# A feature-interaction kernel: turned rows in four loads, the tail in two, Scalar issuing loads of chunks 1 to 5, and idle products around chunk 0

## The diff under test

- The turned rows of a chunk come in four loads of 32 partitions instead of two of 128 partitions, with the same 128 KB.
- The tail of `items` (the rows after the first 108) comes in two loads in the front part (instead of four) and one in the back part (instead of none). The front part has six loads, the back part four; 127 rows are used instead of 128.
- ScalarE's queue issues the back and turned loads of chunks 1 to 5, each two chunks ahead of its own work; Sync issues the front loads and stores of these chunks and all loads from chunk 6 on. In chunk 0 the two share the loads as before.
- `diagonal` writes its 40 fields in two instructions (32 and 8) instead of one; the order of the fields in the second layer is another, and the host orders the weights to match.
- Ten 128x128 fp32 products, whose results nobody reads, run on TensorE before chunk 0 and ten after it, the latter once ScalarE has copied chunk 0's sums.

The host's index tables and two renamed indices are left out below.

```diff
@@ -53,32 +53,30 @@
 STORES = 2
 
 
-A, B, C = (0, 1, 4, 14), (0, 2, 9, 17), (0, 5, 16)
+A, B, C, T = (0, 1, 4, 14), (0, 2, 9, 17), (0, 5, 16), 6
 TAIL = 3 * CIRCLE
-SIXTH = CIRCLE // 6
-SHARED = 4
+TAIL_ROWS = CIRCLE // 2
+QUADS = TAIL + TAIL_ROWS + 1
+SHARED = 3
 REPEATED = (CIRCLE, CIRCLE, 0, 1, 0, 0)
 FRONT = (
     (0, CIRCLE, 0, 2, CIRCLE_AT + A[0], A[1] - A[0]),
     REPEATED,
     (CIRCLE, CIRCLE, 1, 2, CIRCLE_AT + C[0], C[1] - C[0]),
     (2 * CIRCLE, CIRCLE, 0, 2, CIRCLE_AT + B[0], B[1] - B[0]),
-    (TAIL, SIXTH, 0, 4, CIRCLE_AT, SIXTH),
-    (TAIL + SIXTH, SIXTH, 0, 4, CIRCLE_AT + 2 * SIXTH, SIXTH),
-    (TAIL + 2 * SIXTH, SIXTH, 0, 4, CIRCLE_AT + 4 * SIXTH, SIXTH),
-    (TAIL + 3 * SIXTH, 2, 0, 4, 0, 1),
+    (TAIL, TAIL_ROWS, 0, 2, CIRCLE_AT, T),
+    (TAIL + TAIL_ROWS, 1, 0, 4, 0, 1),
 )
 
 
-TURNED_AT = (2 * PACK, 0)
-J_ROWS = tuple(range(TURNED_AT[0], TURNED_AT[0] + ROWS)) + tuple(range(2 * PACK))
-ONES = J_ROWS.index(FILL)
-J_FIELDS = tuple(j for j in range(J) if j != ONES)
+TURN_STEP = CIRCLE_AT + CIRCLE - ROWS
+J_FIELDS = tuple(j for j in range(J) if j != FILL)
 
 BACK = (
     (0, CIRCLE, 2, 2, CIRCLE_AT + A[2], A[3] - A[2]),
     (CIRCLE, CIRCLE, 3, 1, CIRCLE_AT + C[2], 0),
     (2 * CIRCLE, CIRCLE, 2, 2, CIRCLE_AT + B[2], B[3] - B[2]),
+    (TAIL, TAIL_ROWS, 2, 2, CIRCLE_AT + TAIL_ROWS, T),
 )
 
 
@@ -107,6 +105,9 @@
 W1_PIECES = 8
 W1_AFTER = range(1, 5)
 MLP_AFTER = 5
+
+
+BY_SCALAR = range(1, 6)
 DENSE_ROWS = 32
 
 
@@ -280,6 +281,24 @@
                     steps = [[0, CIRCLE // LAST], [COLS, LAST], [1, COLS]]
                 eng.dma_start(dst, bass.AP(scratch.tensor, at + row * COLS, steps)).then_inc(done[slot], 16)
 
+        def wait_for_rows(eng, c):
+            h = span_of(c)
+            eng.wait_ge(*stored_before[c])
+            if h is not None:
+                eng.wait_ge(small_stored, 16 * CHUNKS * (h + 1))
+            if c >= SLOTS:
+                eng.wait_ge(pairs_done, 3 * (c - SLOTS + 1))
+
+        def load_turned(eng, c):
+            slot = c % SLOTS
+            if c >= SLOTS:
+                eng.wait_ge(turned_done, c - SLOTS + 1)
+            for r in range(STRIPS):
+                eng.dma_start(turn_in[r * ROWS:(r + 1) * ROWS, slot],
+                              bass.AP(scratch.tensor, c * S_ROWS * COLS + r * P,
+                                      [[COLS, ROWS], [TURN_STEP * COLS, 2], [1, P]])
+                              ).then_inc(turned_loaded[slot], 16)
+
         @block.sync
         def _(sp):
             def store_part(c, lo, hi, row):
@@ -300,27 +319,12 @@
                     store_part(c, 1, 1 + AGAIN, AGAIN_AT)
 
             def load(c):
-                h = span_of(c)
-                sp.wait_ge(*stored_before[c])
-                if h is not None:
-                    sp.wait_ge(small_stored, 16 * CHUNKS * (h + 1))
-                if c >= SLOTS:
-                    sp.wait_ge(pairs_done, 3 * (c - SLOTS + 1))
+                wait_for_rows(sp, c)
                 load_parts(sp, c, FRONT[0:SHARED] if c == 0 else FRONT, front_loaded)
 
             def load_rest(c):
                 load_parts(sp, c, BACK[0:1] if c == 0 else BACK, back_loaded)
-                load_turned(c)
-
-            def load_turned(c):
-                slot = c % SLOTS
-                if c >= SLOTS:
-                    sp.wait_ge(turned_done, c - SLOTS + 1)
-                for n in range(2):
-                    at = (c * S_ROWS + TURNED_AT[n]) * COLS
-                    sp.dma_start(turn_in[:, slot, n, :],
-                                 bass.AP(scratch.tensor, at, [[P, STRIPS], [COLS, ROWS], [1, P]])
-                                 ).then_inc(turned_loaded[slot], 16)
+                load_turned(sp, c)
 
             def load_ids(h):
                 if h >= 2:
@@ -364,7 +368,8 @@
                 load(c)
                 if c in STORES_AHEAD:
                     store(c + 1)
-                load_rest(c)
+                if c not in BY_SCALAR:
+                    load_rest(c)
                 if c in LOAD_IDS:
                     load_ids(LOAD_IDS[c])
                 if c in W1_AFTER:
@@ -423,6 +428,11 @@
                 act.wait_ge(*stored_before[0])
                 load_parts(act, 0, FRONT[SHARED:], front_loaded)
                 load_parts(act, 0, BACK[1:], back_loaded)
+
+            def load_rest(c):
+                wait_for_rows(act, c)
+                load_parts(act, c, BACK, back_loaded)
+                load_turned(act, c)
 
             def store_small(h):
                 act.wait_ge(small_ready, groups_up_to(h))
@@ -506,6 +516,7 @@
             share_load()
             copy_dense(1)
             store_small(0)
+            load_rest(1)
             for c in range(ALL):
                 k, s = divmod(c, CHUNKS)
                 if c in STORED_IN:
@@ -525,6 +536,8 @@
                 if k >= 1 and s == 3:
                     relu_hid2(k - 1)
                 copy_x1(c)
+                if c + 2 in BY_SCALAR:
+                    load_rest(c + 2)
                 if k >= 1 and s == 3:
                     copy_score(k - 1)
             for r in range(0, BANKS, 2):
@@ -553,13 +566,14 @@
                     dve.wait_ge(*back_before[c])
                 at, count = ((0, 2), (2, 2), (4, 3))[n]
                 for x in range(count):
-                    last = nc.vector.tensor_tensor(by_block(pairs[:, buf, at + x, :]), by_strip(items[:, slot, FACTOR[n], :]),
-                                                   by_strip(items[:, slot, x, :]), ALU.mult)
+                    last = nc.vector.tensor_tensor(by_block(pairs[0:QUADS, buf, at + x, :]),
+                                                   by_strip(items[0:QUADS, slot, FACTOR[n], :]),
+                                                   by_strip(items[0:QUADS, slot, x, :]), ALU.mult)
                 last.then_inc(pairs_done, 1)
 
             def turn(c):
                 slot = c % SLOTS
-                dve.wait_ge(turned_loaded[slot], 32 * (c // SLOTS + 1))
+                dve.wait_ge(turned_loaded[slot], 16 * STRIPS * (c // SLOTS + 1))
                 if c >= 1:
                     dve.wait_ge(diag_done, c)
                 nc.vector.transpose(turned[:].rearrange("p q (n i) -> p n q i", n=2),
@@ -569,11 +583,13 @@
                 dve.wait_ge(turned_done, c + 1)
                 if c >= SPREADS:
                     dve.wait_ge(gram_done, BANKS * (c - SPREADS + 1))
-                nc.vector.tensor_tensor(
-                    spread_e[:, c % SPREADS],
-                    turned[:, :, 0:J, None].to_broadcast([P, BLOCKS, J, SB]),
-                    consts_sb[:, None, None, C_MASK:C_EYE].to_broadcast([P, BLOCKS, J, SB]),
-                    ALU.mult).then_inc(diag_done, 1)
+                for lo, hi, at in ((0, ROWS, 0), (ROWS, J, 2 * ROWS - TURN_STEP)):
+                    last = nc.vector.tensor_tensor(
+                        spread_e[:, c % SPREADS, :, lo:hi, :],
+                        turned[:, :, at:at + hi - lo, None].to_broadcast([P, BLOCKS, hi - lo, SB]),
+                        consts_sb[:, None, None, C_MASK:C_EYE].to_broadcast([P, BLOCKS, hi - lo, SB]),
+                        ALU.mult)
+                last.then_inc(diag_done, 1)
 
             def small_rests(n, step):
                 lo, hi = first_slot[n * GROUP], first_slot[(n + 1) * GROUP]
@@ -682,6 +698,10 @@
                     nc.tensor.matmul(gram_ps[m][:], wtd_strips_sb[rows, :], dense_sb[rows, half * 512:half * 512 + 512],
                                      start=True, stop=True).then_inc(dense_done, 1)
 
+            def keep_busy(count):
+                for n in range(count):
+                    nc.tensor.matmul(x1_ps[:, 0:P], wtd_strips_sb[:], wtd_strips_sb[:], start=True, stop=True)
+
             def spread_ids(n):
                 h, f = GROUPS_OF[n]
                 for x in range(GROUP):
@@ -713,14 +733,14 @@
                 elif g in FIRST_GROUP[2:]:
                     pe.wait_ge(pairs_done, 3 * c + FIRST_GROUP.index(g, 1))
                 for q in range(BLOCKS):
-                    mm = nc.tensor.matmul(x1_block(q), pairs[:, c % 2, 1 + g, q * P:(q + 1) * P], w0[:, g, :],
+                    mm = nc.tensor.matmul(x1_block(q), pairs[0:QUADS, c % 2, 1 + g, q * P:(q + 1) * P], w0[0:QUADS, g, :],
                                           start=(g == 0 and q % 2 == 0), stop=ends, skip_group_check=True)
                 if ends:
                     mm.then_inc(x1_done, 2)
 
             def sum_squares(c):
                 for q in (0, 2, 1, 3):
-                    rows = slice(q // 2 * HALF, q // 2 * HALF + HALF)
+                    rows = slice(q // 2 * HALF, min(q // 2 * HALF + HALF, QUADS))
                     mm = nc.tensor.matmul(x1_block(q), pairs[rows, c % 2, 0, q * P:(q + 1) * P], ws[rows, :],
                                           start=False, stop=(c + 1 < ALL), skip_group_check=True)
                     if q % 2 == 1 and c + 1 < ALL:
@@ -809,6 +829,7 @@
```

(19 more changed lines are left out.)

## What the kernel has to compute

```python
# e: (1024, 39, 16), row ids[:, f] of table f
x = e
for W in (W0, W1):                        # (128, 39*39), (128, 128*39)
    inter = (x[:, :, None, :] * e[:, None, :, :]).reshape(B, last * 39, 16)
    x = einsum('bid,hi->bhd', inter, W)   # (B, 128, 16)
    outs.append(x.sum(axis=-1))
h = concatenate(outs + [dense_ctx], axis=1)   # (B, 272)
h = relu(h @ W_top1 + b_top1)             # 512
h = relu(h @ W_top2 + b_top2)             # 256
y = h @ W_top3                            # 1
```

## The kernel as it stood

| what | us |
|---|---|
| median of 3 runs | 411.12 |
| lowest, highest | 407.69, 411.15 |
| the profiled execution, its time | 410.99 |
| the profiled execution, its span | 408.9 |
| TensorE busy | 374.6 |
| GpSimd busy | 273.0 |
| VectorE busy | 217.1 |
| ScalarE busy | 91.1 |

### One profiled run, no edit

The page is one execution under the profiler, slowest core; times in us unless marked ns, Lnnn a source line. Parts: engine busy times, 40 slices in busy tenths (PEclk is TensorE's granted clock), DMA queues, the critical chain, the costliest instruction groups (busy, mean ns, idle before and its releaser), DMA issues.

```text
span 408.9 us, 10259 instructions
## 1 busy us (share of the span) xinstructions
PE 374.6 (92%) x4272; PEld 356.8 (87%) x4272; DVE 217.1 (53%) x376; ACT 91.1 (22%) x224; POOL 273.0 (67%) x270
## 2 busy tenths in 40 slices
PE   1658599799989999899999999999999999999987
PEld 1428489789989999899999999999999999999976
DVE  2955596686694864845265516560657064455000
ACT  6240002210222101321042104210331033202312
POOL 5777777787777777777777777777777777600000
PEclk9999769989989999899999999999999999999999
DMA  7866787786646662366666666666554455541000
GB/s 238 216 122 125 173 201 183 168 222 148 163 94 162 161 150 57 49 162 161 143 140 136 135 144 138 146 145 129 123 117 102 74 132 118 115 114 45 2 2 0
DMA packets 102493, 52.67 MB, mean 129 GB/s; under 512 B 71952, under 2 KB 84752, under 8 KB 102384
## 3 DMA queue, kind: packets, MB, share of 16 engines
q1 hardware_dynamic: 86270, 48.99, 48.3%
q0 software_dynamic: 8448, 2.18, 6.0%
q10 hardware_dynamic: 7730, 0.86, 1.5%
HBM read 48.04 MB, written 3.95 MB: 127 GB/s over the span
## 4 chain that ended last, share of the span: by engine, by line
PE 78%; DMA 8%; SPq 5%; POOL 4%; issue 2%; DVE 2%; ACT 0%; DVEq 0%
PE x_ps L716 38%; PE misc_ps L752 17%; PE gram_ps L737 8%; DMA scratch<-emb 5%; PE x_ps L724 4%; POOL emb L394 4%; SPq L281 4%; PE misc_ps L768 4%; PE hot_bank L702 2%; PE misc_ps L761 2%; PE misc_ps L760 2%; DMA emb<-table_dram,rows_sb 1%; DMA turn_in<-scratch 1%; DVE pairs L556 1%; PE misc_ps L775 1%
## 5 line engine op out<-in xcount | busy, mean ns | idle before, releaser
L394 POOL DMA_INDIRECT emb<-table_dram,rows_sb x264 | 271.8, 1030 | 80.3 <-issue 78.2
L716 PE MATMUL x_ps<-w,pairs 128*128 128x128 f32 x1536 | 197.2, 286 | 13.1 <-DVE pairs L556 13.1
L556 DVE TENSOR_TENSOR pairs<-items 128x512 f32<-128x512 f32 x224 | 140.8, 682 | 119.9 <-PE x_ps L724 81.7
L716 PEld LDWEIGHTS x_ps<-w,pairs 128*128 128x128 f32 x1536 | 186.1, 200 | 16.2 <-DVE pairs L556 7.8
L752 PE MATMUL misc_ps<-gram,w_sb 128*128 128x128 f32 x624 | 71.1, 275 | 1.1 <-DVE gram L623 1.1
L752 PEld LDWEIGHTS misc_ps<-gram,w_sb 128*128 128x128 f32 x624 | 70.3, 192 | 1.2 <-issue 1.2
L450 ACT COPY gram<-gram_ps 128x320 f32<-128x320 f32 x126 | 45.6, 453 | 41.0 <-PE misc_ps L761 23.7
L440 ACT COPY x_sb<-x_ps 128x512 f32<-128x512 f32 x32 | 18.7, 585 | 144.3 <-PE x_ps L724 125.9
L600 DVE TENSOR_TENSOR hot<-ids_f,row_numbers 125x1280 bf16<-125x1280 f16 (+1 forms) x56 | 38.7, 752 | 0.6 <-DMA row_numbers<-numbers_dram 0.6
L737 PE MATMUL gram_ps<-spread_e,x_sb 32*128 32x80 f32 x1024 | 36.3, 278 | 0.7 <-ACT x_sb L440 0.7
L737 PEld LDWEIGHTS gram_ps<-spread_e,x_sb 32*128 32x128 f32 x1024 | 31.5, 186 | 4.6 <-ACT x_sb L440 0.9
(11 more groups left out here) (41 smaller groups left out, 104.2 us busy)
## 6 DMA issues: line engine op xcount, KB each, us to landing
items<-scratch SPq DMA_DIRECT2D x159, 144.0 KB
items<-scratch SPq DMA_DIRECT2D x63, 72.0 KB
items<-scratch SPq DMA_DIRECT2D x93, 48.0 KB
emb<-table_dram,rows_sb POOLq DMA_INDIRECT x264, 6.7
turn_in<-scratch SPq DMA_DIRECT2D x64, 64.0 KB
w_sb<-w_dram SPq DMA_DIRECT2D x7, 320.0 KB
scratch<-emb SPq DMA_DIRECT2D x32, 40.0 KB
scratch<-emb SPq DMA_DIRECT2D x15, 80.0 KB
```

Source lines behind the costliest of these rows:

```text
L394: pool.indirect_dma_start(out=emb[:, e, g, :], out_offset=None, in_=table, in_offset=bass.IndirectOffsetOnAxis(ap=rows_sb[:, c, g:g + 1], ...
L556: last = nc.vector.tensor_tensor(by_block(pairs[:, buf, at + x, :]), by_strip(items[:, slot, FACTOR[n], :]), by_strip(items[:, slot, x, :] ...
L716: mm = nc.tensor.matmul(x1_block(q), pairs[:, c % 2, 1 + g, q * P:(q + 1) * P], w0[:, g, :], start=(g == 0 and q % 2 == 0), stop=ends, ski ...
```

## Timing with the edit

New time over old: 1.0102, so slower.

The changed kernel took 414.06 us (median of 8 runs, 412.97 to 416.26) beside 408.92 us for the kernel before (8 runs, 407.69 to 411.79): a ratio of 1.0102, 95% interval 1.0067 to 1.0137, so about 1% slower. The profiled execution took 414.05 us, with a span of 412.3 us and a mean granted clock of 0.979 (0.971 before). TensorE ran at a better clock and still ended later.

The account below looks back on a forecast made before the run. Load waits and a lower clock were taken to bound TensorE until chunk 5, then its own work. Entering chunk 5 some 5 to 7 us earlier, capped near 4.7, gave 411.1 - 4.6 = 406.5 us, range 402.8 to 410.6.

Parts of the forecast that it names:

- Rows about 4 us earlier by chunk 4: Loads of the early chunks: Scalar issuing beside Sync and two fewer tail loads per store bring rows about 4 us earlier.
- Two fewer tail loads ahead of each store: Front loads of the early chunks: counted with Scalar's issuing in the rows arriving about 4 us earlier, no size alone.
- The idle products give back 3.3 us in chunks 0 and 1: TensorE's first two chunks: a fuller clock saves 2 us in chunk 0 and 1.3 us in chunk 1.
- A cap of 4.7 us on the gain: Last chunks: GpSimd gathers until 356.5 us, leaving about 5 us slack, so the gain stops near 4.7 us.
- The way to the other side: Chunks 1 to 5: delayed front loads and stores outweigh the clock gain, late turned rows slip; about 413 us, chance 0.09.
- the three additional issues per chunk: Chunks 1 to 5: extra load issues that, with concurrent queues, could delay Sync's front loads and stores; no separate size.

## Afterwards

### Why the prediction was wrong

The prediction was 406.5 us, a gain of 4.6 us, with 9% for a loss of over 1%. It started from 411.1 us, where eight runs of the kernel before gave 408.92. The kernel became 1.0% slower. **The main cause is that Scalar issues the back and turned loads of chunks 1 to 5 beside Sync's front loads and stores.** Put back to Sync, with all else changed, the kernel takes 407.78 us instead of 414.06; added alone to the kernel before, it makes 419.02 us of 409.55.

- **Rows about 4 us earlier by chunk 4, since Scalar issues the later loads beside Sync: this step failed.** The later loads were issued earlier (turned rows of chunk 4 from 70.24 us on instead of 72.46), but the front rows and the next stores came later. Chunk 1's front rows took 9.34 us from issue to first use, 7.36 before and 5.71 with Sync issuing all. That alone cost little, since chunk 1's last pairs ended at 50.24 us (50.53 before); the wait for the stores is what cost time. Each chunk's loads wait for its own store, and this store is issued while the chunk ahead is being loaded. In one queue the store stands ahead of that chunk's back loads; in two it shares the DMA engines with them. In a kernel that held Scalar's loads until the next store had landed, chunk 2's store landed 3.1 us after its issue; with Scalar's loads beside it, in the same kernel otherwise, after 6.5 us. The time from one chunk's front loads to the next (the step) rose from 9.74 to 10.55 us, 2.4 us over three chunks, instead of falling; chunk 4's front loads were issued at 67.91 us instead of 64.83. The prediction said that "both queues share the same DMA engines", and gave it no price. The Trainium skill, DMA: Bandwidth & Descriptors, "Issuing engines are not separate DMA queues", states that transfers started by Scalar and Sync run on the same 16 DMA engines and interleave, and that a second issuer saves only the time to issue, usually small beside the transfer. The runs are in line with one set of engines: over 40 us they moved 170 GB/s with two issuers and 189 with one. The issue time was not small here: Sync was spared 2.5 us (1.35 + 1.12) for chunk 1 and 4.1 to 4.5 us for each of chunks 2 to 4, by the kernel before. It spent all of that and more waiting for stores: 6.1, 5.7 and 5.5 us for those of chunks 2 to 4, where it had waited 0.7, 0.2 and 0.6.
- **A second loss was not seen at all.** A store of small embeddings that chunk 5 waits for comes after chunk 4's loads in Scalar's program: issued at 72.27 us instead of 68.19, it held chunk 5's loads until 81.00 us (74.98 before). With this store moved ahead the kernel took 412.61 us, a ratio of 1.0048 instead of 1.0102; this part is the smaller one, and the two intervals (up to 1.0075 and from 1.0067) overlap slightly; the second layer first started 2.0 us earlier by it, of 4.9 us lost.
- **Two fewer tail loads ahead of each store help: right as far as the layout as a whole was tried.** The new layout alone, without Scalar's issuing and without idle products, is 0.9% faster than before (406.55 us, ratio 0.9908, 0.9867 to 0.9950); Sync's front loads took 2.81 us to issue instead of 3.50, and the step fell to 9.28 us. Which of its parts (the tail or the turned loads) brings this was not tried apart.
- **The idle products give back 3.3 us in chunks 0 and 1, by the clock: this failed too.** Chunk 1's 48 passes took 10.35 us before and 8.41 with the change, but 8.41 as well in the changed kernel without the idle products, 5.49 for the first half and 2.92 for the second both times: the products behind chunk 0 ended 3.84 us before chunk 1's rows came. Before, TensorE had waited 1.21 us between the halves; with the change no wait there was over 0.21 us. That is what differs in the rows; it wasn't tested as the cause of the faster second half. With Sync issuing all loads, where chunk 1's first products followed right behind them, the idle products did shorten chunk 1 (7.76 us with them, 8.78 without), and the second layer of the second tile still started at the same time (141.02 and 141.06 us). Chunk 0's passes took 5.96 to 8.29 us in four kernels with idle products and 7.05 to 8.48 in four without: 1.2 us less on average, where 2 us had been forecast, and with an overlap. In the changed kernel at 32 to 34 us, behind twenty idle passes and a wait of 1.94 us, they still ran at a granted clock of 0.50, that is 1.2 GHz. Without the idle products the changed kernel took 412.38 us instead of 414.06, and the layout alone 406.55 without and 407.78 with them: both pairs of intervals overlap, so no gain is shown.
- **A cap of 4.7 us on the gain, set by GpSimd's gathers for the last chunks: never reached.** The kernel with Sync issuing all ran 4.3 us ahead at the last but one second layer (353.47 us against 357.77), and the distance to the last second layer, 33.85 us in both, was unchanged. Of the 4.3 us, 1.5 are the clock that the kernel before lost between 160 and 200 us. No run came past the cap, and none tests it.
- The way to the other side that the prediction named, Sync's front loads and stores delayed by the concurrent queues, is what happened, at nearly the time it gave (413 us); its chance was too small. The other half of that sentence, "the three additional issues per chunk", is not what hurt: behind the front loads there are three more, but two fewer in them, 14 in all instead of 13, and with all of them on Sync the kernel was faster than before.

### What to carry to other kernels

Before loads are moved to a second issuing engine, ask which transfer the next step waits for and what stands ahead of it now: one queue is also an order, and a second queue lets the transfers that stood behind the critical one take their share of the same DMA engines. Check too what the engine that takes over the issues has behind them in its own program, as a short store there can become what everything waits for. And clock or compute gains in a stretch are counted only up to what the loads of that stretch allow: here TensorE finished chunk 1 2.8 us earlier than before, and the kernel was slower. Before a shorter row is credited to one part of a change, look at the same row in a kernel without that part.

### What the runs showed of the hardware

- The granted clock in the profile's rows does not always follow TensorE's rate. In the kernel before, chunk 0's passes read 1.00 (first row: stretch, length, busy PE and PEld with their instructions, granted clock, DMA share, GB/s) at a rate of 11 in 2 us; with the change nearly the same rate, 12 in 2 us, reads 0.50 (second row), and 21 passes in 2 us read 1.00 (third row). Read the rate of passes beside the granted clock at such an edge.

```profile
34.00:36.00 2.00, 2.00 (x11) 2.00 (x11) 1.00 0.76 120
```

```profile
32.00:34.00 2.00, 2.00 (x12) 2.00 (x11) 0.50 0.41 45
...
36.00:38.00 2.00, 2.00 (x21) 2.00 (x19) 1.00 0.44 94
```

- The store of chunk 2 (48 KB and 40 KB), issued at 39.1 us, landed 3.8 us after its issue in the kernel before (43.95 - 40.14), at most 4.1 with the new layout and Sync alone (43.82 - 39.71, Sync issuing until 43.72), 6.7 with Scalar's loads beside it (46.77 - 40.11), and 3.1 with no back loads beside or behind it, only a load of weights. With Scalar's loads beside them, but issued 4.8 us ahead of the store instead of 2.9, it was 4.7 us. For the stores of chunks 3 and 4 the kernel before gives only bounds, at most 5.5 and 5.8 us, as Sync was issuing nearly until then; with the change they took 7.0 and 6.1 us. Two issuers, with the same loads as Sync alone, kept the DMA engines less busy over 40 us (share 0.78 instead of 0.85).
- With eight front loads, Scalar's issuing cost far more (a step of 12.18 us) than with six (10.55 us and 10.37 without idle products), though a chunk's turned rows have the same 128 KB in both. Why the old layout suffers more is open.
